# Eight one-hot table lookups instead of three in a recommendation tower

## The chip, the cores and the metric

The kernel runs on one core of one Trainium2 chip. The metric is the device time of one execution in microseconds (us), smaller is better. The profile is of one execution; its span runs from the first to the last instruction. Engines are called PE (TensorE), PEld (its weight loads), DVE (VectorE), ACT (ScalarE), POOL (GpSimd) and SP (SyncE); SPq is the queue from which SP issues its DMAs.

## The reference

```python
e  = jnp.stack([tbl_f[ids[:, f]] for f in range(26)], axis=1)     # 1024 x 26 x 32
x1 = einsum('bik,bjk,hij->bhk', e,  e, W1) + b1[None, :, None]    # W1: 128 x 26 x 26
x2 = einsum('bik,bjk,hij->bhk', x1, e, W2) + b2[None, :, None]    # W2: 128 x 128 x 26
z  = sum over k of concat([x1, x2], axis=1)                       # 1024 x 256
h  = relu(concat([z, dense_ctx], axis=1) @ W_top1 + b_top1)       # 272 -> 512
h  = relu(h @ W_top2 + b_top2)                                    # 512 -> 256
y  = h @ W_top3                                                   # 1024 x 1
```

All is float32. Of the 26 tables eight have 1,000 rows (tables 0, 3, 7, 8, 11, 12, 17 and 23); the others have 1,250, 12,500 or 125,000. A row has 32 numbers. The sum over k makes the two layers functions of products of pairs of fields of one sample, so the kernel works with sums over k of triples of fields, and folds the two weight tensors once, at the start, into small matrices over pairs.

## The kernel before

The 1024 samples are worked off in eight tiles of 128 (`TILES`), numbered 0 to 7. A sample sits at one of 32 places r (`R`) in one of four groups q (`Q`); a group has 32 partitions, one for each k. So after its transpose a tile is `feats`, 128 partitions by 26 fields by 32 places. There is a copy in SBUF (`feats`) and one in PSUM (`feats_ps`). A tile has two halves of 16 places.

**POOL** issues one indirect DMA for each field of a tile (L405): it fetches 128 rows of 32 numbers into `rows`. Tiles 0 to 2 gather all 26 fields, tiles 3 to 7 (called late) the 23 that are not in `HOT` (L53). The order within a tile is that of `GROUPS` (L50): fields 15 to 25, 9 to 14, 4 to 8, 0 to 3. The gather of tile t+2 may start when the ids are there, which SP loads (`load_ids`, L345) after DVE has transposed all of tile t.

**The hot fields** (0, 3 and 8) of the five late tiles, 640 samples, are looked up by matrix products. For a table, DVE writes a one-hot matrix of 125 partitions by 8 chunks by 640 samples from the broadcast ids (`make_one_hot`, L457, eight instructions at L466). There is one buffer for it, and after the first each call waits until PE is done with the one before. PE multiplies the table by it (`hot`, L748, 32 products that the trace shows as 64 at L755), and ACT keeps the result, 128 by 160, in `hot_feats` (`keep_hot`, L867). Table 0 is done during the start of the kernel, table 1 and 2 of the list ahead of tiles 1 and 2 on each engine. In a late tile DVE copies each hot field into `feats` and `feats_ps` (L519, L520).

**DVE** in a tile (`tile`, L512): transposes each group (L479 to `feats`, L480 to `feats_ps`), multiplies pairs of fields (`products`, L483, at L488) into `pairs` of half 0 and half 1, and copies fields 0 to 8 into `blocks` (L504), a block-diagonal operand. It signals `pairs_made` once for each half. Half h of `pairs` may be overwritten when PE has filled the banks of that half of the tile before (`half_free`). After tile t it runs `add_dense` for tile t-1.

**ACT** in a tile: keeps z of the tile before (L882, L883), drains twelve PSUM fills into `sums` (L874), does the relus of the tile before in between (L887, L892), and then makes fields 9 to 25 of `blocks` for the next tile (`make_blocks`, L861, at L856), half 0 and then half 1.

**PE** in a tile (`tile`, L737): twelve fills (`sums_fill`, L673, at L683, 128 products in the trace), with the first hidden layer of the tile before after the third fill (L718, L719), then its second (L726), then z2 (L692, first 52 products, then 18 that wait for SP's packed sums), the output of the tile before (L733), and z1 (L697 to L701). Fill 0 waits for `blocks_made` and `pairs_made` of half 0, fill 6 for those of half 1. For tile 0 there is one dense product (L654) between the fills and z.

**SP** issues the loads at the start (three hot tables at L340 among them), then the packing of the weights (L356, L375), then in each tile `load_ids` and `move_sums` (L359), which packs the sums when ten fills are drained.

Each engine's order is fixed by this program text; an instruction that waits holds back all that stands behind it on its engine. The waits that the steps below speak of are these:

```python
            def make_one_hot(i):
                ...
                if i:
                    dve.wait_ge(hot_made, i)
```

## Time and profile before

| what | us |
|---|---|
| median of 3 runs | 290.86 (288.88 to 291.48) |
| span of the profiled execution | 287.1 |
| PE busy in it | 249.1 |
| DVE busy | 195.2 |
| POOL busy | 186.8 |
| ACT busy | 141.2 |
| POOL's gathers, L405, 193 of them | 185.2 |
| PE's fills, L683, 1,024 products | 107.1 |
| ACT's column copies, L856, 68 of them | 47.9 |
| DVE's column copies, L504, 112 of them | 31.8 |
| DVE's one-hot writes, L466, 24 of them | 11.8 |

The median of the runs is 3.8 us above the span of the profiled execution, which holds no time outside the first and last instruction. Busy times of engines overlap. What matters is which of them the others wait for in each stretch: PE's twelve fills of a tile can't start before DVE's products and ACT's column copies of that tile, and those can't before the gathers have landed.

### The profile page before, as it was taken

The numbers are of one execution on the slowest core, as the hardware profiler recorded it, in microseconds if no ns is written. First come the engines' busy times: TensorE is split into PE (matmuls) and PEld (weight loads), VectorE is DVE, ScalarE is ACT, GpSimd is POOL, SyncE is SP. The second block draws the span as 40 slices with busy tenths as digits, with TensorE's granted clock in tenths as the row PEclk, the third lists the DMA queues.
The fourth block names the chain that finished last, engine by engine and source line by source line (L and its number), as shares of the span: only waits on it lengthen the run. The fifth ranks groups of instructions, "written<-read, shape, count | busy, mean of one in ns | idle before, by whom it ended". The sixth has DMA issues, their size and how long they took to land.

```text
span 287.1 us, 6274 instructions
## 1 busy us (share of the span) xinstructions
PE 249.1 (87%) x2233; PEld 230.1 (80%) x2233; DVE 195.2 (68%) x932; ACT 141.2 (49%) x264; POOL 186.8 (65%) x200
## 2 busy tenths in 40 slices
PE   1999765997899849998499989988998499999996
PEld 0465455997899839997499989987998499999996
DVE  3899859965994579609974799469808976694001
ACT  0777797474344442538135825563437235825402
POOL 6777777777777777777777777777777777300000
PEclk9999995999999986999779999999999689999999
DMA  5950011111101110111100210111011001100000
GB/s 142 356 174 12 14 17 35 21 32 35 17 13 30 34 18 14 17 31 33 16 14 16 45 23 15 26 38 16 14 29 33 14 14 14 43 3 0 18 21 3
DMA packets 13405, 10.45 MB, mean 36 GB/s; under 512 B 5370, under 2 KB 11955, under 8 KB 13381
## 3 DMA queue, kind: packets, MB, share of 16 engines
q1 hardware_dynamic: 7205, 6.97, 8.4%
q0 software_dynamic: 6176, 3.17, 7.1%
q8 instruction: 14, 0.23, 0.4%
q14 instruction: 10, 0.08, 0.1%
HBM read 7.84 MB, written 0.00 MB: 27 GB/s over the span
## 4 chain that ended last, share of the span: by engine, by line
POOL 54%; issue 18%; PE 17%; DMA 4%; DVE 3%; SPq 2%; ACT 0%; POOLq 0%
POOL rows L405 54%; PE banks L683 9%; PE banks L692 4%; DMA rows<-in_tbl,idx 2%; DVE pairs L488 2%; SPq L356 2%; DMA sums<-sums 1%; DVE blocks L504 1%; PE banks L718 1%; PE banks L726 1%; PE banks L719 1%; DMA idx<-in_ids 1%; PE banks L828 1%; PE banks L733 0%; PE banks L820 0%
## 5 line engine op out<-in xcount | busy, mean ns | idle before, releaser
L405 POOL DMA_INDIRECT rows<-in_tbl,idx x193 | 185.2, 960 | 59.6 <-issue 58.5
L683 PE MATMUL banks<-blocks,pairs 128*87 128x64 f32 (+1 forms) x1024 | 107.1, 270 | 20.8 <-DVE pairs L488 15.0
L683 PEld LDWEIGHTS banks<-blocks,pairs 128*87 128x87 f32 (+1 forms) x1024 | 105.4, 186 | 22.4 <-issue 22.2
L488 DVE TENSOR_TENSOR pairs<-banks,feats 128x176 f32<-128x176 f32 (+10 forms) x512 | 98.7, 314 | 2.0 <-PE banks L683 1.4
L874 ACT ACTIVATE sums<-banks 121x432 f32<-121x432 f32 (+1 forms) x96 | 52.0, 550 | 61.0 <-PE banks L683 61.0
L692 PE MATMUL banks<-sums,wr_mem 121*128 121x128 f32 (+3 forms) x560 | 66.2, 276 | 6.8 <-DMA sums<-sums 6.8
L692 PEld LDWEIGHTS banks<-sums,wr_mem 121*128 121x128 f32 (+3 forms) x560 | 63.8, 192 | 9.0 <-DMA sums<-sums 8.4
L856 ACT ACTIVATE blocks<-feats 32x272 f32<-32x272 f32 (+2 forms) x68 | 47.9, 704 | 13.5 <-DVE banks L480 12.6
L479 DVE STREAM_TRANSPOSE feats<-rows 128x352 f32<-128x352 f32 (+4 forms) x32 | 12.0, 374 | 52.6 <-DMA rows<-in_tbl,idx 52.6
L504 DVE COPY blocks<-banks 32x80 f32<-32x80 f32 (+1 forms) x112 | 31.8, 284 | 1.6
L670 PE MATMUL banks<-s,wr_mem 128*128 128x361 f32 x52 | 16.2, 473 | 0.0
L455 DVE TENSOR_TENSOR u_mem<-u_mem 128x54 f32<-128x54 f32 (+24 forms) x103 | 15.6, 223 | 0.8 <-ACT u_mem L851 0.2
L670 PEld LDWEIGHTS banks<-s,wr_mem 128*128 128x128 f32 x52 | 10.0, 195 | 7.2 <-issue 1.6
L643 DVE TENSOR_SCALAR h_sb<-banks,vectors_sb 128x128 f32<-128x128 f32 x2 | 0.7, 352 | 20.6 <-PE banks L823 20.5
L654 PE MATMUL banks<-dense_sb,wt_d 128*128 128x512 f32 x16 | 9.3, 721 | 6.0 <-DMA dense_sb<-in_dense_t 6.0
L851 ACT ACTIVATE u_mem<-banks 128x361 f32<-128x361 f32 x26 | 12.3, 473 | 3.5 <-PE banks L670 0.2
L726 PE MATMUL banks<-h_sb,wt_sb 128*128 128x128 f32 x112 | 13.8, 276 | 0.0
L726 PEld LDWEIGHTS banks<-h_sb,wt_sb 128*128 128x128 f32 x112 | 13.1, 192 | 0.0
L887 ACT ACTIVATE h_sb<-h_sb 128x512 f32<-128x512 f32 x7 | 4.4, 629 | 15.3 <-DVE h_sb L549 15.3
L466 DVE TENSOR_SCALAR one_hot<-hot_idx,row_sb 125x640 f32<-125x640 int32 x24 | 11.8, 563 | 0.0
L718 PE MATMUL banks<-z_sb,wt_z 128*128 128x128 f32 x56 | 11.5, 287 | 0.0
L480 DVE STREAM_TRANSPOSE banks<-rows 128x352 f32<-128x352 f32 (+4 forms) x32 | 11.2, 349 | 0.0
(62 smaller groups left out, 147.3 us busy)
## 6 DMA issues: line engine op xcount, KB each, us to landing
rows<-in_tbl,idx POOLq DMA_INDIRECT x193, 2.4
wr_mem<-in_w_t SPq DMA_DIRECT2D x2, 832.0 KB, 7.7
hot_idx<-in_hot_ids SPq DMA_DIRECT2D x3, 320.0 KB, 8.4
sums<-sums SPq DMA_DIRECT2D x8, 102.5 KB
wt_z<-in_wt SPq DMA_DIRECT2D x1, 512.0 KB, 8.9
wt_sb<-in_wt SPq DMA_DIRECT2D x1, 512.0 KB, 10.4
cross<-sums SPq DMA_DIRECT2D x8, 49.5 KB
hot_table<-in_tbl SPq DMA_DIRECT2D x3, 125.0 KB
```

The lines of the kernel that those rows point to most:

```text
L405: pool.indirect_dma_start(rows[t % 2][:, f * K:(f + 1) * K], None, tables[f], bass.IndirectOffsetOnAxis(ap=idx[t % 2][:, f:f + 1], axis=0) ...
L455: return dve.tensor_tensor(to, to, part, ALU.add)
L488: return dve.tensor_tensor(pairs[h][:, :, row:row + n].rearrange("p r w -> p w r"), feats_ps[:, bs, rs], feats[:, a:a + 1, rs].broadcast_t ...
L504: dve.tensor_copy(blocks[h][part, :, 1 + fs.start:1 + fs.stop, q].rearrange("p r f -> p f r"), feats_ps[part, fs.start:fs.stop, rs])
L670: pe.matmul(banks[:, U_RING[j % len(U_RING)], 0:US], w2_sb[:, j, :], s1[:, :], start=True, stop=True).then_inc(u_made, 1)
L683: last = pe.matmul(banks[0:ROWS[c], RING[k % 3], (r - r0) * width:(r - r0 + 1) * width], pairs[h][:, r % RH, at_row:at_row + ROWS[c]], blo ...
L692: last = pe.matmul(z_ps[:, 1, :], wr[0:n, unit, :], sums[0:n, unit, :], start=(unit == Z2_UNITS[0][0]), stop=(unit == Z2_UNITS[1][-1]))
L718: pe.matmul(h1_ps[:, m, :], wt1_z[:, 0, ms], z_sb[:, 0, :], start=True, stop=False)
L726: last = pe.matmul(h2_ps[:, m, :], wt2_sb[:, c, m * P:(m + 1) * P], h1_sb[:, c, :], start=(c == 0), stop=(c == TOP1 // P - 1))
L851: act.activation(u_mem[:, j, :], banks[:, U_RING[j % len(U_RING)], 0:US], ACT.Copy).then_inc(u_kept, 1)
L856: last = act.activation(blocks[h][part, :, 1 + lo:1 + hi, q].rearrange("p r f -> p f r"), feats[part, lo:hi, h * RH:(h + 1) * RH], ACT.Copy)
L874: act.activation(sums[0:ROWS[c], UNIT0[c]:UNIT0[c] + COLS[c], r0 * Q:(r0 + RPB[c]) * Q].rearrange("w c (r q) -> w c r q", q=Q), banks[0:RO ...
```

## The change

The fields are reordered (`ORDER`), so that the eight hot tables are fields 1 to 8: tables 0, 3, 7, 8, 11, 12, 17 and 23. Ids, the two weight tensors and the list of tables are permuted on the host in the same way. A late tile gathers the fields 15 to 25, 9 to 14 and 0, which is 18.

The one-hot matrix has two buffers, and the second, the hot tables and `hot_feats` lie in `u_mem`, whose first use ends with the weights' transposes. So nothing hot happens ahead of tile 0 any more. The ids have three slots. On DVE four one-hot matrices are made ahead of tile 1 and four ahead of tile 2. PE does the products 0 and 1 after tile 0's fills, 2 and 3 after its z, 4 and 5 within tile 1 after `hidden2`, 6 and 7 after tile 1. All go to bank 6, so a product waits until ACT has kept the one before. ACT keeps 4 to 7 in tile 1 before it makes the columns of tile 2. SP loads the eight tables after the weights are packed, and five rows of ids between the ids and the moves of the sums of tiles 0 and 1.

In a late tile DVE copies the eight hot fields at once (two instructions), makes no columns, and starts with the products of group 2; ACT makes all 26 fields' columns, and waits for `all_made` for it.

```diff
-HOT = (0, 3, 8)
+ORDER = (2, 0, 3, 7, 8, 11, 12, 17, 23, 9, 13, 16, 18, 20, 24, 1, 4, 5, 6, 10, 14, 15, 19, 21, 22, 25)
+HOT = range(1, 9)
+HOT_SLOTS = 3
+HOT_BEFORE = (0, 4, 8)
...
+        one_hot = [sb("one_hot", [P, HOT_CHUNKS, Q * HOT_N])[:, :, :],
+                   u_flat[:, 0:HOT_CHUNKS * Q * HOT_N].rearrange("p (c n) -> p c n", c=HOT_CHUNKS)]
...
-        HOT_BANKS = (4, 6, 6)
+        hot_ps = banks[:, 6, 0:HOT_N]
...
             def load_hot_ids(i):
+                if i >= HOT_SLOTS:
+                    sp.wait_ge(hot_ready, i + 1 - HOT_SLOTS)
...
+            for i, f in enumerate(HOT):
+                sp.dma_start(hot_tables[0:size, i, :, :],
+                             tables[f].rearrange("(p c) k -> p c k", c=HOT_CHUNKS)).then_inc(
+                                 hot_tables_loaded, 16)
+            load_ids(0, 0)
+            load_hot_ids(HOT_SLOTS)
+            move_sums(0, 0)
+            load_hot_ids(HOT_SLOTS + 1)
+            load_ids(0, 1)
+            for i in range(HOT_SLOTS + 2, len(HOT)):
+                load_hot_ids(i)
+            move_sums(0, 1)
...
             def make_one_hot(i):
...
+                if i == 1:
+                    dve.wait_ge(bank_filled, TURNS)
+                if i >= 2:
+                    dve.wait_ge(hot_made, i - 1)
...
+                if late:
+                    hot = hot_feats[:, :, bass.ds(g * (2 * R) + (t - HOT0) * R, R)]
+                    dve.tensor_copy(feats[:, HOT.start:HOT.stop, :], hot)
+                    dve.tensor_copy(feats_ps[:, HOT.start:HOT.stop, :], hot).then_inc(feats_made[2], 1)
+                    half_free(0)
+                    dve.wait_ge(feats_made[2], g * 2 + (t + 1))
+                    make_rows(0, 2, columns=False)
+                    rows_of(0)
+                    make_rows(0, 0)
+                    rows_of(1)
+                    make_rows(0, 1)
+                    rows_of(3)
+                    make_rows(0, 3, columns=False).then_inc(pairs_made, 1)
+                    half_free(1)
+                    for n in (2, 0, 1, 3):
+                        last = make_rows(1, n, columns=False)
+                    last.then_inc(pairs_made, 1)
+                    return
...
-            make_one_hot(0)
...
             for t in range(1, HOT0):
-                if t < len(HOT):
-                    make_one_hot(t)
+                for i in range(HOT_BEFORE[t - 1], HOT_BEFORE[t]):
+                    make_one_hot(i)
                 tile(0, t)
...
             for k in range(len(FILLS)):
                 sums_fill(0, 0, k)
             pe.wait_ge(dense_kept, len(DENSE_PARTS) - 1)
+            hot(0)
+            hot(1)
             dense_part(len(DENSE_PARTS) - 1)
             pe.wait_ge(weights_moved, 16 * (len(PACKS) + 1))
             z(0, 0)
             z_rest(0, 0)
+            hot(2)
+            hot(3)
             pe.wait_ge(top_loaded, 16 * 2)
+            tile(0, 1, hots=(4, 5))
+            hot(6)
+            hot(7)
+            tile(0, 2)
...
+                if late:
+                    act.wait_ge(all_made, g * 2 + (t + 1))
+                for h in range(HALVES):
+                    columns(h, 0 if late else MID0, FIELDS).then_inc(blocks_made, 1)
...
+            keep_hot(0)
+            keep_hot(1)
             keep_dense(len(DENSE_PARTS) - 1)
+            keep_hot(2)
+            keep_hot(3)
             make_blocks(0, 1)
+            tile(0, 1, hots=(4, 5, 6, 7), late=False)
+            tile(0, 2)
```

## Rows read from the trace of the kernel before

**Rows 1.** The page: busy time of each engine, and the chain that ended last.
```profile
PE 249.1 (87%) x2233; PEld 230.1 (80%) x2233; DVE 195.2 (68%) x932; ACT 141.2 (49%) x264; POOL 186.8 (65%) x200
POOL 54%; issue 18%; PE 17%; DMA 4%; DVE 3%; SPq 2%; ACT 0%; POOLq 0%
```

**Rows 2.** Groups by form, POOL's gathers: busy us, mean ns | idle before, releaser.
```profile
L405 POOL DMA_INDIRECT rows<-in_tbl,idx x193 | 185.2, 960 | 59.6 <-issue 58.5 <-DMA idx<-in_ids 1.1
```

**Rows 3.** Timeline of PE: start us, duration us, line, what, count [idle before <- releaser].
```profile
60.31 1.04 PE L654 MATMUL banks<-dense_sb,wt_d 128*128 128x512 f32 x2
...
68.89 2.27 PE L692 MATMUL banks<-sums,wr_mem 128*128 128x128 f32 x18 [1.66 <-DMA sums<-sums]
...
71.76 2.38 PE L755 MATMUL banks<-one_hot,hot_table 125*32 125x160 f32 x64
74.99 3.13 PE L683 MATMUL banks<-blocks,pairs 128*121 128x108 f32 x32 [0.85 <-issue]
...
90.95 5.97 PE L692 MATMUL banks<-sums,wr_mem 121*128 121x128 f32 x52
...
108.27 5.24 PE L683 MATMUL banks<-blocks,pairs 128*121 128x108 f32 x32 [4.58 <-issue]
...
140.34 5.89 PE L683 MATMUL banks<-blocks,pairs 128*121 128x108 f32 x32 [4.00 <-DVE pairs L488]
...
169.37 3.06 PE L683 MATMUL banks<-blocks,pairs 128*121 128x108 f32 x32
...
194.82 0.39 PE L701 MATMUL banks<-cross,wr_mem 117*128 117x128 f32 x2
196.59 3.15 PE L683 MATMUL banks<-blocks,pairs 128*121 128x108 f32 x32 [1.38 <-DVE pairs L488]
...
226.76 5.71 PE L683 MATMUL banks<-blocks,pairs 128*121 128x108 f32 x32 [3.98 <-DVE pairs L488]
...
255.02 1.84 PE L683 MATMUL banks<-blocks,pairs 128*121 128x108 f32 x16
```

**Rows 4.** Timeline of DVE around tile 1, same columns.
```profile
51.84 3.78 DVE L466 TENSOR_SCALAR one_hot<-hot_idx,row_sb 125x640 f32<-125x640 int32 x8
55.55 0.53 DVE L479 STREAM_TRANSPOSE feats<-rows 128x352 f32<-128x352 f32 x1
...
60.94 0.38 DVE L479 STREAM_TRANSPOSE feats<-rows 128x192 f32<-128x192 f32 x1 [2.32 <-DMA rows<-in_tbl,idx]
...
69.05 0.34 DVE L479 STREAM_TRANSPOSE feats<-rows 128x160 f32<-128x160 f32 x1 [2.81 <-DMA rows<-in_tbl,idx]
...
72.08 0.31 DVE L479 STREAM_TRANSPOSE feats<-rows 128x128 f32<-128x128 f32 x1 [0.34 <-DMA rows<-in_tbl,idx]
...
81.90 4.06 DVE L466 TENSOR_SCALAR one_hot<-hot_idx,row_sb 125x640 f32<-125x640 int32 x8
```

**Rows 5.** ACT: keeping a hot product; columns for tile 1, then the 26-field form.
```profile
L869 ACT ACTIVATE hot_feats<-banks x3: 304/304/304, 33.9 to 103.8; 128x160 f32<-128x160 f32 x3
...
61.98 5.74 ACT L856 ACTIVATE blocks<-feats 32x272 f32<-32x272 f32 x8
...
L856 ACT ACTIVATE blocks<-feats 32x416 f32<-32x416 f32 x4 | 3.9, 964 | 0.1
```

**Rows 6.** Stretches where PE is idle; the column after POOL's is the granted clock.
```profile
103.75:108.27 4.52, 0.00 (x1) 0.04 (x1) 3.15 (x16) 0.84 (x3) 3.49 (x4) 0.73 0.12 18
136.30:140.34 4.04, 0.04 (x2) 0.01 (x1) 3.92 (x21) 0.72 (x3) 3.09 (x4) 0.96 0.12 16
```

**Rows 7.** SP's queue: the hot tables at the start, and ids in a quiet stretch.
```profile
7.71 3.92 SPq L340 DMA_DIRECT2D hot_table<-in_tbl  x3
...
50.02 0.47 SPq L349 DMA_DIRECT2D idx<-in_ids  x1
```

**Rows 8.** Timeline of POOL: a gather beside DVE's one-hot writes, and one after them.
```profile
51.80 1.13 POOL L405 DMA_INDIRECT rows<-in_tbl,idx  x1 [0.30 <-issue]
...
56.05 0.94 POOL L405 DMA_INDIRECT rows<-in_tbl,idx  x1 [0.30 <-issue]
```

More of the change, by code:

```diff
@@ L56 @@
 HOT_CHUNKS = 8
+HOT_SLOTS = 3
+HOT_BEFORE = (0, 4, 8)
 GATHERED = [[f for f in fs if f not in HOT] for fs in GROUPS]
-assert HOT0 % 2 and all(fs == list(range(fs[0], fs[-1] + 1)) for fs in GATHERED) and len(HOT) <= HOT0
+assert sorted(ORDER) == list(range(FIELDS)) and HOT0 % 2 and not GATHERED[2] and GATHERED[3] == [0]
 def triangle(n, first=0):
@@ L270, in dlrm_tower @@
         folds = sem("folds")
-        hot_ids_loaded = [sem("first_hot_ids_loaded"), sem("more_hot_ids_loaded")]
+        row_loaded = sem("row_loaded")
+        hot_ids_loaded = [sem(f"hot_ids_loaded{slot}") for slot in range(HOT_SLOTS)]
         hot_tables_loaded = sem("hot_tables_loaded")
@@ L376, in _ @@
                          wr[0:REST_ROWS, REST_UNIT, :]).then_inc(weights_moved, 16)
-            for t in range(2):
-                load_ids(0, t)
-                move_sums(0, t)
+            for i, f in enumerate(HOT):
+                size = tables[f].shape[0] // HOT_CHUNKS
+                sp.dma_start(hot_tables[0:size, i, :, :],
[9 more added lines that the diff above has]
+            move_sums(0, 1)
             with sp.Fori(1, LOOPS) as g:
@@ L515, in tile @@
                 dve.wait_ge(blocks_made, g * (2 * HALVES) + HALVES * t)
-                if late:
-                    for i, f in enumerate(HOT):
-                        hot = hot_feats[:, i, bass.ds(g * (2 * R) + (t - HOT0) * R, R)]
-                        dve.tensor_copy(feats[:, f, :], hot)
-                        dve.tensor_copy(feats_ps[:, f, :], hot)
                 def rows_of(n):
@@ L735, in output, with tile @@
                 last.then_inc(y_made, 1)
-            def tile(g, t):
+            def tile(g, t, hots=()):
                 for k in range(len(FILLS)):
@@ L743, in tile @@
                 hidden2(g, t - 1)
+                for i in hots:
+                    hot(i)
                 z(g, t)
@@ L768, in _ @@
             pe.wait_ge(u_kept, FIELDS)
-            hot(0)
             pe.wait_ge(ident_made, 1)
@@ L773, in _ @@
             for k in range(TURNS):
-                if RING[k % 3] == HOT_BANKS[0] and k < 3:
-                    pe.wait_ge(hot_kept, 1)
                 if k >= 3:
@@ L791, in _ @@
             z_rest(0, 0)
+            hot(2)
+            hot(3)
             pe.wait_ge(top_loaded, 16 * 2)
-            for t in range(1, HOT0):
-                if t < len(HOT):
-                    hot(t)
-                tile(0, t)
+            tile(0, 1, hots=(4, 5))
+            hot(6)
+            hot(7)
+            tile(0, 2)
             with pe.Fori(HOT0 // 2, LOOPS) as g:
@@ L897, in keep_y, with tile @@
                 act.activation(y_sb[:, bass.ds(g * (2 * P) + t * P, P)], y_ps, ACT.Copy).then_inc(y_kept, 1)
-            def tile(g, t):
+            def tile(g, t, hots=(), late=True):
                 keep_z(g, t - 1)
@@ L906, in tile @@
                 keep_h2(g, t - 1)
-                make_blocks(g, t + 1)
+                for i in hots:
+                    keep_hot(i)
+                make_blocks(g, t + 1, late)
                 keep_y(g, t - 1)
@@ L915, in _ @@
             columns(0, MID0, FIELDS)
-            keep_hot(0)
             for k in range(TURNS):
@@ L932, in _ @@
                 drain(0, 0, k)
+            keep_hot(0)
+            keep_hot(1)
             keep_dense(len(DENSE_PARTS) - 1)
+            keep_hot(2)
+            keep_hot(3)
             make_blocks(0, 1)
-            for t in range(1, HOT0):
-                if t < len(HOT):
-                    keep_hot(t)
-                tile(0, t)
+            tile(0, 1, hots=(4, 5, 6, 7), late=False)
+            tile(0, 2)
             with act.Fori(HOT0 // 2, LOOPS) as g:
@@ L971 @@
     x = {name: np.asarray(a) for name, a in inputs.items()}
-    ids = x["ids"].reshape(TILES, R, Q, FIELDS).transpose(0, 2, 1, 3).reshape(BATCH, FIELDS)
+    order = list(ORDER)
+    ids = x["ids"][:, order].reshape(TILES, R, Q, FIELDS).transpose(0, 2, 1, 3).reshape(BATCH, FIELDS)
     hot_ids = ids.reshape(TILES, Q, R, FIELDS)[HOT0:, :, :, list(HOT)].transpose(3, 1, 0, 2).reshape(len(HOT), -1)
@@ L994 @@
     out = nc.dram_tensor("out_y", (1, BATCH), F32, kind="ExternalOutput").ap()
-    tables = [aps.pop(f"tbl_{f}") for f in range(FIELDS)]
+    tables = [aps.pop(f"tbl_{f}") for f in ORDER]
     dlrm_tower(nc, tables=tables, out=out, **aps)
```

49 lines of the change are left out of this document (23 added, 26 removed).

## The prediction, made before the changed kernel ran

> **What bounds the kernel now.** I read the page first [rows 1]. PE is busy 87% of the span, yet the chain that ended last runs 54% through POOL's gathers and 17% through PE. So POOL sets the pace and PE is close behind. A gather takes 0.96 us with 0.30 us of issue before it, 1.26 us in all [rows 2]; a late tile of 23 costs 23 x 1.26 = 29.0 us.
>
> Then the timeline of PE [rows 3]. The first fill of tiles 1 to 7 starts at 74.99, 108.27, 140.34, 169.37, 196.59, 226.76 and 255.02; the mean of the six steps is 30.0 us. Tile 4 shows what PE needs when nothing is late: from 169.37 to about 195.05, where z1 is through, 25.7 us, its short wait for SP's packed sums included. Ahead of tiles 2, 3 and 6 PE idles 4.0 to 4.6 us, and its first 32 products then take 5.2 to 5.9 us instead of 3.1. In the idle stretches the granted clock goes from 1.0 to half, 2.4 to 1.2 GHz [rows 6]: a mean of 0.73 over 4.52 us says half speed for 2.4 us of it, 0.96 over 4.04 us for the last 0.3 us. Slow starts make tile 3 last 29.0 us and tile 6 28.3 us where 25.7 would do: 3.3 and 2.6 us each. From tile 7's first fill to the end of the span it is 287.1 - 255.0 = 32.1 us, all PE-bound.
>
> **Late tiles after the change.** POOL issues 18 gathers, 18 x 1.26 = 22.7 us, less than PE's 25.7 us. DVE loses 16 column copies a tile and six small copies, and gains two of 256 elements, which I bound by the 32-element kind at 0.2 us and the transpose of 352 elements at 0.53 us [rows 4]; either is hidden, since tile 1's work on DVE was 81.90 - 55.55 - 5.47 = 20.9 us, less than 25.7, and becomes less. ACT makes all 26 columns in 8 x 0.96 = 7.7 us instead of 5.74 [rows 5]. That starts some 16.5 us after a tile's first fill (the relu behind `hidden2`, whose place is 90.95 - 74.99 = 16.0 us into a tile [rows 3]), so half 0 is ready at about 21 and half 1 at 25. Both are before PE needs them at 25.7 and 33. SP loads the ids of tile t+2 behind `move_sums`; POOL then starts about 10 us before its rows are needed, so this is hidden too. From tile 2 on PE is the bound: tiles 2 to 6 cost 5 x 25.7 = 128.5 us, and the tail 32.1 us. In the kernel before the same stretch, 108.27 to 287.1, takes 178.8; after it 160.6, plus what the clock takes. **This gains 18.2 us, if tile 2 starts no later than now.**
>
> **It starts later, and DVE's order says by how much.** All times are on the old trace's clock; T1 and T2 are the first fills of tiles 1 and 2.
>
> 1. DVE is done with tile 0 at 51.84 [rows 4]. No one-hot write runs beside the first gathers now. A gather beside one takes 0.16 to 0.19 us more [rows 8], and two of tile 0's were: 0.3 us earlier, 51.5. PE's last fill of tile 0 ends at 60.0 instead of 60.3.
> 2. A one-hot matrix costs 3.71 us (51.84 to 55.55) to 4.06 [rows 4]; I take 3.9. Two are written by 59.3.
> 3. The third waits for hot product 0, which now stands behind tile 0's fills, where before it was done ahead of tile 0: 60.0 + 2.45 (71.76 to the copy behind it, 2.38 plus the signal [rows 3]) = 62.45. DVE idles 3.1 us. Then two more: 70.25.
> 4. Tile 1 up to the products of half 0 is 74.99 - 55.55 = 19.4 us less three waits for gathers of 5.47 in sum = 14.0 us [rows 3, 4]. All rows have landed by 72.1, so it runs through: **T1 = 84.2, 9.2 us later than now.** ACT's columns for tile 1 stand behind its fourth `keep_hot`. PE's hot 0 and 1 with ACT's 0.3 between [rows 5] end at 65.2; the dense product and z take 71.76 - 60.31 - 1.66 = 9.8 us, to 75.0; hot 2 and 3 end at 80.3. ACT's half 0 is ready at 80.6 + 2.9 = 83.5. So DVE is last, by under 1 us.
> 5. PE idles 84.2 - 80.3 = 3.9 us ahead of T1, just what makes the clock fall in half of the old cases.
> 6. DVE ends tile 1 with `add_dense` at 84.2 + 6.9 (81.90 - 74.99 [rows 3, 4]) = 91.1 and writes one-hot 4 and 5 by 98.9. One-hot 6 waits for hot product 4, at T1 + 16.0 + 2.45 = 102.7 (I take 103.0, as `hidden1` waits a little for z, which ACT keeps after the columns of tile 1). Then 7.8 us for two and 14.0 us for tile 2's half 0: **T2 = 124.8**, and 127.0 if tile 1 begins at half clock (+2.6, of which 0.4 was that wait).
> 7. PE meanwhile: hot 5 to 105.8, z and output 9.4 (the 9.8 less the dense product's 0.9, and four more at 0.11, the pitch of the 52 in 5.97 us [rows 3]), hot 6 and 7 with a copy between 5.2, to 120.5. It idles 4.3 us, so tile 2 begins at half clock: +2.6 us (bounds 0 and 3.3).
>
> The sum: T2 of 124.8 to 127.0, + 2.6, + 128.5, + 32.1 = 288.0 to 290.2 us of span. The middle, 289.1, is 2.0 us above the old 287.1. So 14 to 16 us of the 18 are given back by T2's delay of 16.5 to 18.7 us, and tile 2's slow start was there before too. With the 3.8 us that the runs' median lies above the span: **292.9 us**.
>
> Break-even is T2 = 287.1 - 32.1 - 128.5 - 2.6 = 123.9.
>
> **Costs that the trace doesn't show.** Eight table loads are issued after the packing, from about 50.0. Three at the start took 3.92 us in a queue that was full, and a load in quiet takes 0.47 [rows 7]: 8 x 0.47 = 3.8 us to 8 x 1.3 = 10.5 us. PE wants them at 60.0. At the low end they are there; at the high end, with 2 to 8 us to land, PE's first hot product, and with it everything from step 3 on, is 2 to 8 us late. I take nothing, since the queue is quiet by then. The five rows of ids each wait for a DVE step that is over early; the last goes out at about 95 and is needed at 107. The packing of tile 0's sums is issued at its old time or up to 2 us later and is needed 6 us later than before. Nothing.
>
> The gathers beside one-hot writes lengthen by 0.17 us [rows 8]; 24 instead of 9 such make 2.6 us on POOL, hidden by DVE's 9 to 16 us of delay. Here the Trainium skill would have it otherwise (SBUF — State Buffer, Who interferes with whom): a DVE instruction in a two-port mode and GpSimd's descriptor writing lock each other out for the whole instruction. The trace agrees that they meet, with 1.13 us against 0.94, but not that one stands still.
>
> **The rivals.**
>
> *A. The clock stays up or DVE is a little quicker.* The waits in steps 3 and 6 swallow six of the eight one-hots, so only small terms are left: no slow start ahead of T1 or T2 gives 285.4, with 3.71 us a one-hot 284.6 and some us less if DVE's second stretch runs closer. In time 287 to 289. For it: 3.9 us of idle is at the border. Against it: two borders must both hold. Faster than 288.0 in time: 0.15.
>
> *B. The tables come late.* Each us late is one us; 2 to 8 us make 291 to 297 of span, 295 to 301 in time. For it: 1 MB within 10 us beside gathers, and PE waits for all eight before the first product. Chance 0.15.
>
> *C. POOL is locked out while DVE writes one-hots.* Then eight matrices cost POOL 8 x 3.9 = 31 us, tile 2's last gather lands at 105 + 28 = 133 instead of 105, DVE's last group of tile 2 comes some 11 us after it would, and the end is at about 300 of span, 304 in time. Rows 8 speak against it: the lengthening is a sixth. Chance 0.03. By the rule of the Trainium skill named above this would be the case.
>
> *D. PE's own work is the bound all through*, DVE keeping up. Then T2 = 60.0 + 9.8 + 8 products at 2.6 (20.8) + 25.7 = 116.3 or so, and the end at 116.3 + 160.6 = 276.9, 281 in time. It needs DVE's 31 us of one-hots to fit into waits, but the trace has only 5.5 us of waits in tile 1 [rows 4], and two new waits for products stand in the way. Chance 0.04, within A's.
>
> **How the numbers follow.** The forecast, steps 1 to 7 with one or two slow starts, has 0.65 and gives 291.8 to 294.0, to which an error of some 2 us in DVE's stretches belongs. A and D together 0.17, B 0.15, C 0.03. About 1% is what a measurement of this kernel can tell from no change, so the borders are 288.0 and 293.8. Of the forecast's 0.65 about 0.42 lies below 293.8 and 0.23 above; B and C are above, with 0.03 of B below. Faster 0.17, within 1% 0.45, slower 0.38. The range reaches into A and B: 286.5 to 298.5.
>
> **What the profile would show.** Right: POOL done at about 225 and with waits for ids, no long wait of DVE for gathers after tile 0, first fills at about 84, 125 to 127, and then every 25.7 us; PE idle about 4 us ahead of tiles 1 and 2 with the wait put down to DVE's products; DVE idle at 59 and at 99 for a hot product. Wrong: a first hot product after 61 (B), gathers of 1.3 us and more beside one-hot writes (C), a late tile that lasts over 26.5 us (then ACT's 26 columns or DVE's new order is not hidden), or tile 2 starting before 120.

## The result, and the profile after

| | median of 4 runs, us | range, us | ratio to before, 95% interval |
|---|---|---|---|
| before | 291.17 | 288.88 to 291.75 | |
| changed | 293.85 | 293.36 to 295.51 | 1.0153 [1.0106, 1.0201] |

The changed kernel is slower by 1.5%. Its profiled execution took 293.69 us, of which the span is 291.9; so 1.8 us lie around the span. Now and then an execution takes over 1.5% longer than the quickest of its kernel; the medians hold such executions, the ratios don't.

The page of the changed kernel, busy time of each engine, then the chain that ended last, then POOL's gathers (busy us, mean ns | idle before):

```profile
PE 256.7 (88%) x2553; PEld 236.8 (81%) x2553; DVE 188.4 (65%) x862; ACT 153.6 (53%) x269; POOL 166.4 (57%) x175
...
PE 56%; DVE 9%; POOL 9%; DMA 9%; SPq 9%; issue 5%; ACT 2%; POOLq 0%
...
L423 POOL DMA_INDIRECT rows<-in_tbl,idx x168 | 164.8, 981 | 62.8 <-issue 53.6
```

Against [rows 1, 2]: 25 gathers fewer, and 20 us less of POOL's time. The chain is now 56% PE, where it was 54% POOL. What the change is for has happened. Yet the span grew by 4.8 us. The timeline of PE shows where (start us, duration us, line, what, count [idle before <- releaser]); it answers to [rows 3]:

```profile
47.95 13.51 PE L711 MATMUL banks<-blocks,pairs 128*121 128x108 f32 x128 [6.59 <-DVE pairs L507]
...
63.77 3.60 PE L787 MATMUL banks<-one_hot,u_mem 125*32 125x160 f32 x64 [2.31 <-issue]
...
88.93 4.64 PE L711 MATMUL banks<-blocks,pairs 128*121 128x108 f32 x32 [3.81 <-DVE pairs L507]
...
105.95 2.38 PE L787 MATMUL banks<-one_hot,u_mem 125*32 125x160 f32 x64
...
123.56 2.38 PE L787 MATMUL banks<-u_mem 125*32 125x160 f32 x64 [0.52 <-ACT u_mem L903]
...
129.89 4.64 PE L711 MATMUL banks<-blocks,pairs 128*121 128x108 f32 x32 [3.94 <-ACT blocks L888]
...
157.22 3.06 PE L711 MATMUL banks<-blocks,pairs 128*121 128x108 f32 x32
...
183.01 3.06 PE L711 MATMUL banks<-blocks,pairs 128*121 128x108 f32 x32
...
259.80 1.84 PE L711 MATMUL banks<-blocks,pairs 128*121 128x108 f32 x16
```

Tile 1 starts at 88.93 (before 74.99), tile 2 at 129.89 (before 108.27), each after almost 4 us without work. Then come the steps 27.3, 25.8, 25.7, 25.8 and 25.2 us, with no idle ahead of a tile, and the tail of 32.1 us. So from tile 2 on the kernel takes 162.0 us in place of 178.8: 16.8 us gained. Ahead of it 21.6 us are lost. The difference is the 4.8 us.

DVE's one-hot matrices in its timeline, the same columns, answering to [rows 4]:

```profile
57.80 3.86 DVE L485 TENSOR_SCALAR u_mem<-hot_idx,row_sb 125x640 f32<-125x640 int32 x8
67.41 4.07 DVE L485 TENSOR_SCALAR one_hot<-hot_idx,row_sb 125x640 f32<-125x640 int32 x8 [5.75 <-PE banks L787]
...
108.51 4.09 DVE L485 TENSOR_SCALAR one_hot<-hot_idx,row_sb 125x640 f32<-125x640 int32 x8 [4.52 <-PE banks L787]
```

The third matrix waits 5.75 us and the seventh 4.52 us for a hot product to free one of the two buffers. The granted clock (the column after POOL's) in the idle stretch ahead of tile 1, in tile 1's first fills, and in hot product 0:

```profile
85.05:88.93 3.88, 0.07 (x5) 0.03 (x1) 3.78 (x20) 3.69 (x7) 2.97 (x4) 0.96 0.26 57
88.93:93.60 4.67, 4.67 (x34) 4.67 (x35) 4.59 (x25) 3.68 (x7) 3.45 (x5) 0.66 0.39 122
63.77:67.30 3.53, 3.53 (x64) 3.03 (x64) 0.00 (x0) 0.00 (x0) 2.69 (x3) 0.64 0.21 51
```

At full clock (2.4 GHz) the first 32 products take 3.06 us and a hot product 2.38. With means of 0.66 and 0.64, so at half clock (1.2 GHz) for about two thirds of the stretch, they took 4.64 and 3.60. Last, SP's queue, the eight tables in one row:

```profile
51.84 4.58 SPq L387 DMA_DIRECT2D u_mem<-in_tbl  x8
```

They were all issued by 56.42. Hot product 0 began at 63.77, 2.3 us after the fills of tile 0 ended at 61.4, though its one-hot matrix was ready at 57.8. The last landing of a table that the trace has is at 63.68.

### The profile page after: what moved, and what is told of

It is laid out like the page before. It is cut to its first block, busy times and chain, and to the rows that moved or that the text cites. A ratio compares the mean times of both kernels' runs of the same rounds, so it can differ in the third digit from the quotient of the medians.

```text
span 291.9 us, 6844 instructions
## 1 busy us (share of the span) xinstructions
PE 256.7 (88%) x2553; PEld 236.8 (81%) x2553; DVE 188.4 (65%) x862; ACT 153.6 (53%) x269; POOL 166.4 (57%) x175
## 4 chain that ended last, share of the span: by engine, by line
PE 56%; DVE 9%; POOL 9%; DMA 9%; SPq 9%; issue 5%; ACT 2%; POOLq 0%
PE banks L711 31%; PE banks L720 9%; POOL rows L423 9%; SPq L364 9%; DMA sums<-sums 7%; DVE pairs L507 5%; PE banks L787 5%; PE banks L746 2%; PE banks L747 2%; DVE u_mem L485 1%; PE banks L761 1%; PE banks L754 1%; DMA rows<-in_tbl,idx 1%; DVE one_hot L485 1%; ACT sums L908 1%
## 5 line engine op out<-in xcount | busy, mean ns | idle before, releaser
L423 POOL DMA_INDIRECT rows<-in_tbl,idx x168 | 164.8, 981 | 62.8 <-issue 53.6
L711 PE MATMUL banks<-blocks,pairs 128*87 128x64 f32 (+1 forms) x1024 | 101.0, 261 | 14.3 <-DVE pairs L507 10.4
L711 PEld LDWEIGHTS banks<-blocks,pairs 128*87 128x87 f32 (+1 forms) x1024 | 100.0, 178 | 15.1 <-issue 10.9
L888 ACT ACTIVATE blocks<-feats 32x416 f32<-32x416 f32 (+2 forms) x68 | 58.5, 861 | 1.5 <-DVE banks L499 0.7
L581 DVE TENSOR_TENSOR h_sb<-banks,h_dense 128x512 f32<-128x512 f32 x7 | 4.8, 692 | 40.3 <-PE banks L747 40.3
L903 ACT ACTIVATE u_mem<-banks 128x160 f32<-128x160 f32 x8 | 2.4, 304 | 39.2 <-PE banks L787 39.2
L485 DVE TENSOR_SCALAR one_hot<-hot_idx,row_sb 125x640 f32<-125x640 int32 x32 | 16.3, 578 | 10.3 <-PE banks L787 10.3
L485 DVE TENSOR_SCALAR u_mem<-hot_idx,row_sb 125x640 f32<-125x640 int32 x32 | 15.4, 549 | 0.0
L525 DVE COPY pairs<-banks 128x80 f32<-128x80 f32 (+1 forms) x32 | 8.8, 276 | 8.4 <-PE banks L711 8.1
L498 DVE STREAM_TRANSPOSE feats<-rows 128x352 f32<-128x352 f32 (+4 forms) x27 | 10.0, 372 | 6.4 <-DMA rows<-in_tbl,idx 6.4
```

Source lines behind the costliest of these rows:

```text
L423: pool.indirect_dma_start(rows[t % 2][:, f * K:(f + 1) * K], None, tables[f], bass.IndirectOffsetOnAxis(ap=idx[t % 2][:, f:f + 1], axis=0) ...
L485: last = dve.tensor_scalar(one_hot[i % 2][0:size, c, :], hot_idx[0:size, i % HOT_SLOTS, :], row_sb[0:size, c:c + 1], None, ALU.is_equal)
L711: last = pe.matmul(banks[0:ROWS[c], RING[k % 3], (r - r0) * width:(r - r0 + 1) * width], pairs[h][:, r % RH, at_row:at_row + ROWS[c]], blo ...
L888: last = act.activation(blocks[h][part, :, 1 + lo:1 + hi, q].rearrange("p r f -> p f r"), feats[part, lo:hi, h * RH:(h + 1) * RH], ACT.Copy)
```

## The experiments

The theory, from the two traces: the fewer gathers bring what was forecast for them. Eight one-hot matrices with their products cost more than that, because DVE writes them between tiles 0 and 2, where it sets when tiles 1 and 2 start, and stands still for buffers meanwhile. The 2.8 us by which the span exceeds the forecast's 289.1 should be the late tables and the start of tile 0. The main rival: not DVE but PE's own products, or the 26 columns that ScalarE now makes, are the cost. "Expected" is each time the text written before the run. The ratios are to the kernel before, run on the same chip.

### Fewer gathers, and no further one-hot work

The kernel before, with 18 gathers instead of 23 in each late tile. It leaves out the new rows of five fields, so it only gives the gain without its price:

```diff
+SKIPPED = (2, 5, 6, 7, 14)
-                    for f in GATHERED[n] if late else fs:
+                    for f in [f for f in GATHERED[n] if f not in SKIPPED] if late else fs:
```

> The kernel before, whose late tiles gather 18 fields instead of 23 and put nothing in their place: fields 2, 5, 6, 7 and 14 of tiles 3 to 7 keep the rows of an earlier tile, so this part of the computation is left out. It is the gain without its price. Theory (late tiles are then bound by PE, 25.7 us each, and what the changed kernel loses is all ahead of tile 2): tile 2 starts at about 108 as before, then 5 x 25.7 + 2.6 + 32.1, a span near 271, 16 us below 287.1. Rival (something else in a late tile ends last once the gathers are fewer, for instance DVE's column copies): steps of 27 us and more, a span of 277 or above.

Measured: 275.54 us, ratio 0.9467 [0.9405, 0.9529]; span 277.1. The starts of tiles 2, 3 and 4 in PE's timeline:

```profile
109.63 4.76 PE L684 MATMUL banks<-blocks,pairs 128*121 128x108 f32 x32 [4.46 <-issue]
...
140.75 4.79 PE L684 MATMUL banks<-blocks,pairs 128*121 128x108 f32 x32 [3.65 <-DVE pairs L489]
...
168.34 3.06 PE L684 MATMUL banks<-blocks,pairs 128*121 128x108 f32 x32
```

The gathers alone bring 291.2 - 275.5 = 15.7 us, not the 18.2 of the forecast's gain. The traced execution, at 279.05 us, is the longest of the four; the other three have spans of 272.4 to 274.1, and I had written down 271. The largest miss in the trace is one step: tile 3 still starts 31.1 us after tile 2 (28.3 expected), since its rows are gathered behind tile 2's full 26. From there on the steps are 27.6, 25.65, 25.8 and 25.2. In the changed kernel tile 2 is so late that its successor's rows are there. The one-hot work of five more tables, in the places where it now stands, then costs 293.85 - 275.5 = 18.3 us (about 20 by the two ratios, 1.0153 and 0.9467).

### The tables loaded early

The next runs take single terms of the loss. First the wait of hot product 0:

```diff
-        hot_tables = u_flat[:, TABLES0:HOT_FEATS0].rearrange("p (f c k) -> p f c k", f=len(HOT), c=HOT_CHUNKS)
+        hot_tables = sb("hot_tables", [P, len(HOT), HOT_CHUNKS, K])
+            sp.wait_ge(u_kept, 13)    # the eight table loads follow here, not behind the packing
```

> The changed kernel, with the eight hot tables in memory of their own and loaded from about 20 us on, long before the first product. Theory (the first hot product waited for the tables, 2.3 us, then ran at half clock for 1.2 us more, and DVE's third one-hot and all behind it waited for that product): tile 1 starts 3 to 4 us earlier, tile 2 too, 289.5 to 291 in time against 293.9. Rival (DVE's own work is the bound in this stretch, its waits cost nothing): no change, 293 to 295.

Measured: 290.41 us, ratio 0.9995 [0.9956, 1.0033]; span 288.2. PE's timeline, hot product 0 and the first fills of tiles 1 and 2:

```profile
61.62 2.38 PE L788 MATMUL banks<-one_hot,hot_tables 125*32 125x160 f32 x64
...
85.58 4.64 PE L712 MATMUL banks<-blocks,pairs 128*121 128x108 f32 x32 [3.94 <-DVE pairs L508]
...
126.32 4.44 PE L712 MATMUL banks<-blocks,pairs 128*121 128x108 f32 x32 [3.71 <-ACT blocks L889]
```

Product 0 follows tile 0's fills at once and runs at full clock; tiles 1 and 2 start 3.35 and 3.57 us earlier, and 3.4 us come off the time (4.6 by the two ratios, each good to 0.4% or 0.5%). So the wait for the tables was real. In the first trace of the changed kernel it is 2.3 us of idle, and product 0 took 1.2 us longer since it ran mostly at half clock. The 1.2 us are not always there: in the second trace of the same kernel ("changed again" below, the same time) product 0 came after 2.91 us of idle and took 2.38.

### The first one-hot matrix ahead of the folds

```diff
-HOT_BEFORE = (0, 4, 8)
+HOT_BEFORE = (1, 4, 8)
+            make_one_hot(0)      # at the start, where DVE is idle
```

> The changed kernel, with the first one-hot matrix written at its old place, ahead of DVE's folds, where DVE idles 3.8 us. Theory (DVE's one-hots ahead of tile 1 wait for hot product 0 anyway): DVE idles 9 to 10 us instead of 5.8 before its third one-hot and the time stays within 0.5%. Rival (it is the sum of DVE's one-hot work that delays tile 1): 3.9 us less, 290 in time.

Measured: 294.77 us, ratio 1.0148 [1.0087, 1.0210]. DVE's timeline, the third matrix:

```profile
66.26 4.07 DVE L485 TENSOR_SCALAR one_hot<-hot_idx,row_sb 125x640 f32<-125x640 int32 x8 [8.74 <-PE banks L788]
```

Four us less work for DVE ahead of the third matrix, and the wait for the product grows from 5.75 to 8.74. It's the product that holds the third matrix, not DVE's load: the forecast's step 3 stands.

### PE kept busy ahead of tiles 1 and 2

```diff
+            def filler(n, kept):
+                pe.wait_ge(hot_kept, kept)
+                for _ in range(n):
+                    pe.matmul(banks[:, 6, 2 * P:3 * P], wt2_sb[:, 0, 0:P], wt2_sb[:, 1, 0:P], start=True, stop=True)
+            filler(14, 4)
             tile(0, 1, hots=(4, 5))
             hot(6)
             hot(7)
+            filler(14, 8)
             tile(0, 2)
```

> The changed kernel, with 14 idle products of 128 x 128 on PE, 3.1 us, in each of its two idle stretches ahead of tile 1 and tile 2; their result is not used. Theory (a stretch of 3.8 us idle lets the clock fall to 1.2 GHz, and the first 32 products of a tile then take 4.6 instead of 3.1 us): both tiles start at full clock, 1.6 us less on each, both on the path, 3 us less, about 290.5. Rival (the slow starts are hidden by DVE's later waits): under 1 us less, 293 to 294; products that run into the tile's start would make it later.

Measured: 291.21 us, ratio 1.0034 [1.0000, 1.0067]; span 289.4, mean clock 0.982 where the changed kernel has 0.965. PE's timeline:

```profile
88.37 3.13 PE L711 MATMUL banks<-blocks,pairs 128*121 128x108 f32 x32
...
128.36 3.13 PE L711 MATMUL banks<-blocks,pairs 128*121 128x108 f32 x32 [0.16 <-issue]
```

Both tiles now start at full clock. This gives 2.6 us in all (3.5 by the two ratios), so 1.3 to 1.7 for each slow start, not 2.6 for each as the forecast's steps 6 and 7 have it. The first 32 products are 1.5 us faster each time, but later in each tile PE waits 0.30 and 0.36 us for ScalarE's drains, which it did not before.

### Two matrices moved into tile 2

One-hot 6 and 7 are written after DVE's part of tile 2, with their products inside tile 2.

```diff
-HOT_BEFORE = (0, 4, 8)
+HOT_BEFORE = (0, 4, 6)
+            make_one_hot(6)      # after DVE's tile 2
+            make_one_hot(7)
-            hot(6)
-            hot(7)
-            tile(0, 2)
+            tile(0, 2, hots=(6, 7))
```

> The changed kernel with its last two one-hot matrices written by DVE after tile 2 instead of ahead of it, and their products on PE within tile 2, behind its second hidden layer, instead of ahead of it; all the work stays. Theory (the place is what costs: ahead of tile 2 DVE waits for hot product 4 and PE then for DVE): tile 2 starts at about 121 instead of 130, without idle time and at full clock, PE does 5.8 us more within tile 2, tile 3 starts at about 152 instead of 157, and the time is 288 to 290. Rival (the price is the amount of hot work, wherever it stands): no change, 293 to 295.

Measured: 294.85 us, ratio 1.0171 [1.0113, 1.0228], so no better than the change itself. Tile 2 did start 8.5 us earlier, at 121.42. But one tile on, in DVE's timeline and then PE's:

```profile
143.24 0.29 DVE L546 COPY feats<-u_mem 128x256 f32 x1 [8.44 <-ACT u_mem L903]
```

```profile
155.26 5.88 PE L713 MATMUL banks<-blocks,pairs 128*121 128x108 f32 x32 [3.50 <-ACT blocks L888]
```

My expectation missed this. The late tiles take their hot fields from `hot_feats` with one copy, and that waits for the last `keep_hot`. So product 7 inside tile 2 holds DVE for 8.44 us in tile 3, and the whole gain is given back there. The eighth product is wanted before DVE's tile 3, wherever the matrices are written.

### The late columns back on DVE

```diff
-                    make_rows(0, 2, columns=False)
+                    make_rows(0, 2)
...
-                    columns(h, 0 if late else MID0, FIELDS).then_inc(blocks_made, 1)
+                    columns(h, MID0, FIELDS).then_inc(blocks_made, 1)
```

The other `columns=False` of late tiles go in the same way.

> The changed kernel, with DVE making the columns of fields 0 to 8 of the late tiles again, as in the kernel before, and ACT only the others. Theory (late tiles are bound by PE with 9 us to spare on DVE and some on ACT): late tiles stay at 25.7 us each and the time within 0.5% of 293.9. Rival (giving the columns to ACT is what makes 25.7 possible): late tiles of 27 us and more, 300 or above. Other rival (ACT's longer columns delay something): a shorter time.

Measured: 293.93 us, ratio 1.0147 [1.0096, 1.0198]. PE's timeline, tiles 3 and 4:

```profile
159.10 3.06 PE L711 MATMUL banks<-blocks,pairs 128*121 128x108 f32 x32
...
184.73 3.06 PE L711 MATMUL banks<-blocks,pairs 128*121 128x108 f32 x32
```

The step is 25.6 us, as with ScalarE's columns (25.8). That part of the change costs and brings nothing in the late tiles, for either engine has time over there. This rival falls.

### What was DVE's wait, and what ScalarE's, ahead of tile 2?

In the changed kernel the trace gives ScalarE's columns for half 0, L888, as what tile 2 waited for. ScalarE's timeline shows when they ran, after it had kept hot product 7, and DVE's shows its last pairs:

```profile
126.20 5.66 ACT L888 ACTIVATE blocks<-feats 32x272 f32<-32x272 f32 x8
```

```profile
128.84 3.41 DVE L507 TENSOR_TENSOR pairs<-banks,feats 128x144 f32<-128x144 f32 x16
```

Half 0 is the first four of ScalarE's eight, ready at 129.0 to 129.1, and the first four of DVE's sixteen, ready at 129.8. Tile 2 starts at 129.89. So two chains end within 1 us, and DVE's, not the one that the trace names, is the later. Two edits, each aimed at one chain, and both together, beside the changed kernel once more. The first makes the columns ahead of keeping 6 and 7; the second puts products 4 and 5 behind fills 8 and 11 of tile 1, so that DVE's seventh matrix waits less (on ScalarE `keep_hot` of 4 and 5 moves along with them):

```diff
-                for i in hots:
+                for i in [i for i in hots if i < 6]:
                     keep_hot(i)
                 make_blocks(g, t + 1, late)
                 keep_y(g, t - 1)
+                for i in [i for i in hots if i >= 6]:
+                    keep_hot(i)
```

```diff
+                    if hots and k in (8, 11):
+                        pe.wait_ge(h1_added, g * 2 + t)
+                        hot(4 if k == 8 else 5)
                 hidden2(g, t - 1)
-                for i in hots:
-                    hot(i)
```

> The changed kernel as it is, beside the next three on one chip. Both theories: 1.0% to 2.0% above the kernel before, 293 to 295.

> The changed kernel, with ACT keeping the hot products 6 and 7 after it has made tile 2's columns instead of before. Theory (tile 2 waits for two chains that end within 1 us of each other, DVE's products at 129.9 and ACT's columns at 129.1 on the changed kernel's trace): tile 2 still starts at about 129.9, but hot product 7 runs 3 us later, so PE idles 1 to 2 us instead of 3.9 and keeps its clock; 1.6 us less in all. Rival (the trace names ACT's columns as the releaser, so they alone are the bound): tile 2 starts at 127 or before, 4 us less in all.

> The changed kernel, with hot product 4 behind the ninth fill of tile 1 and 5 behind the twelfth, so that DVE waits less for them before its one-hots 6 and 7. Theory (two chains, as above): DVE starts tile 2 some 3.6 us earlier, but ACT's columns behind the last product stay at 129, so tile 2 starts under 1 us earlier and the time changes by less than 1 us. Rival (DVE's wait for hot product 4 is the whole price there): 3.6 us less.

> Both edits together: products 4 and 5 earlier, and ACT's columns of tile 2 ahead of its last two keeps. Theory (each chain hides the other, so only both together give the start): tile 2 starts at about 126, straight after hot product 7 and at full clock, 4 to 6 us less than the changed kernel, more than the two edits alone in sum. Rival (only one of the chains is real): as much as the better of the two alone.

| | us | ratio to before | tile 2's first fill |
|---|---|---|---|
| changed again | 293.91 | 1.0152 [1.0124, 1.0180] | 129.87 |
| columns first | 294.14 | 1.0133 [1.0099, 1.0168] | 131.10 |
| 4 and 5 earlier | 293.20 | 1.0113 [1.0082, 1.0143] | 129.09 |
| both | 289.71 | 1.0002 [0.9978, 1.0027] | 127.58 |

PE's timeline, one fence for each of the last three, and DVE's last pairs of the same three:

```profile
127.45 3.72 PE L787 MATMUL banks<-u_mem 125*32 125x160 f32 x64 [3.07 <-ACT u_mem L903]
131.10 3.45 PE L711 MATMUL banks<-blocks,pairs 128*121 128x108 f32 x32
```

```profile
129.09 5.88 PE L711 MATMUL banks<-blocks,pairs 128*121 128x108 f32 x32 [3.12 <-ACT blocks L889]
```

```profile
127.58 3.13 PE L711 MATMUL banks<-blocks,pairs 128*121 128x108 f32 x32 [1.22 <-issue]
```

```profile
130.01 3.41 DVE L507 TENSOR_TENSOR pairs<-banks,feats 128x144 f32<-128x144 f32 x16
```

```profile
126.35 3.39 DVE L507 TENSOR_TENSOR pairs<-banks,feats 128x144 f32<-128x144 f32 x16
```

```profile
126.52 3.41 DVE L507 TENSOR_TENSOR pairs<-banks,feats 128x144 f32<-128x144 f32 x16
```

Neither edit alone moves the time by more than the intervals can tell; together they take 4.2 us off. Half 0 of DVE's pairs is ready 1.0 us after the start of each of these lines. Columns first makes hot product 7 wait 3.07 us for ScalarE's `keep_hot`, and it then takes 3.72 us and ends at 131.1; DVE's pairs are there at 131.0. I had expected PE to keep its clock here and to save 1.6 us; it did not. With 4 and 5 earlier DVE is ready at 127.3, and now ScalarE's columns, at 129.05, are what tile 2 waits for. Both together start tile 2 right behind DVE's pairs at 127.5, after 1.22 us of idle and at full clock, which is part of why the two give more than their sum. (Starts in different executions are shifted against each other: from tile 1 to tile 3 the four take 69.1, 69.6, 69.2 and 64.0 us.) That also tells how far the releaser in a trace may be trusted: of two chains that end within 1 us it can name the earlier, and it never says what the others would allow.

### The hot work put into the gaps

From these readings a version that should beat both kernels. The first four tables have memory of their own, and so do the kept features; one-hot 0 is written ahead of the folds, and the products are spread, two of them into the stretch ahead of tile 0, where PE waits anyway. The main lines of the edit:

```diff
-HOT_BEFORE = (0, 4, 8)
+HOT_BEFORE = (2, 4, 7)
+OWN = 4
+            make_one_hot(0)      # ahead of the folds
-            for n in range(2, len(GROUPS)):
-                transpose(0, 0, n)
+            transpose(0, 0, 2)
+            make_one_hot(1)
+            transpose(0, 0, 3)
+            make_one_hot(7)      # after tile 2
+            hot(0)               # PE: ahead of the transposes
...
+            hot(1)               # ahead of tile 0's fills
...
-            tile(0, 1, hots=(4, 5))
+            tile(0, 1, early=(4,), hots=(5,))   # 4 behind fill 8
```

Products 2 and 3 follow tile 0's fills and its z, 6 follows tile 1, and 7 follows fill 8 of tile 2. ScalarE makes the columns of tiles 1 and 2 ahead of keeping products 3 and 6, and two rows of ids are loaded early.

> The changed kernel with all its hot work, laid into idle stretches: one-hot 0 ahead of DVE's folds, one-hot 1 where DVE waits for tile 0's last rows, the products 0 and 1 ahead of tile 0, 2 behind its fills, 3 behind its z, 4 and 7 behind the ninth fill of tiles 1 and 2, 5 behind tile 1's second hidden layer, 6 after tile 1; four tables and the kept features in memory of their own, two rows of ids loaded early. Theory (the price was in waits between DVE and PE, not in the work): tile 1 starts at 77 to 79, tile 2 at 110 to 113, tile 3 28 us later, the span is 273 to 277 and the time 275 to 280, below both kernels. Rival (five more tables cost what they save): 288 or above.

Measured: 278.42 us, ratio 0.9623 [0.9569, 0.9677]; span 275.6. PE's timeline, the first fills of tiles 0 to 3 and of tile 7:

```profile
49.42 14.93 PE L729 MATMUL banks<-blocks,pairs 128*121 128x108 f32 x128 [6.64 <-DVE pairs L522]
...
78.47 3.14 PE L729 MATMUL banks<-blocks,pairs 128*121 128x108 f32 x32
...
112.11 3.13 PE L729 MATMUL banks<-blocks,pairs 128*121 128x108 f32 x32 [1.18 <-issue]
...
140.96 3.06 PE L729 MATMUL banks<-blocks,pairs 128*121 128x108 f32 x32
...
243.56 1.84 PE L729 MATMUL banks<-blocks,pairs 128*121 128x108 f32 x16
```

Tile 1 starts 10.5 us and tile 2 17.8 us earlier than in the changed kernel, with the same eight matrices and products. The version is 3.8%, or 11 us, faster than the kernel before, and 15.4 us faster than the changed kernel. This is the strongest evidence for the theory and against its main rival: PE's products and DVE's matrices are all still there, so it was their places, with the waits and the late tables that belong to them, that cost the change its gain. What each single move brings in this version was not taken apart.

Its tile 0 still fills at half clock at first (14.93 us for 128 products). Fourteen idle products ahead of it, where PE waits 6.64 us, were meant to take that away:

```diff
+            pe.wait_ge(top_loaded, 16 * 2)
             hot(0)
...
             hot(1)
+            for _ in range(14):
+                pe.matmul(banks[:, 7, 0:P], wt2_sb[:, 0, 0:P], wt2_sb[:, 1, 0:P], start=True, stop=True)
             for k in range(len(FILLS)):
                 sums_fill(0, 0, k)
```

> The kernel with its hot work in gaps, with 14 idle products on PE behind hot product 1, ahead of tile 0, where PE idles 6.6 us and the 128 products of tile 0's fills then take 14.9 us; their result is not used. Theory (half of that idle time filled keeps the clock at 2.4 GHz into tile 0, whose fills need 12.2 us at full speed, and the kernel is bound by PE from there to its end): 2 to 2.7 us less than the kernel with its hot work in gaps, 275 to 277. Rival (tile 1 waits for its own gathers, so that tile 0's fills are hidden): no change, 278 to 279.

Measured: 278.00 us, ratio 0.9571 [0.9520, 0.9621], an interval that overlaps the last one; in PE's timeline:

```profile
47.06 12.22 PE L729 MATMUL banks<-blocks,pairs 128*121 128x108 f32 x128 [0.39 <-issue]
...
76.57 4.76 PE L729 MATMUL banks<-blocks,pairs 128*121 128x108 f32 x32 [3.12 <-DVE pairs L522]
```

The fills are 2.7 us faster. But tile 1 waits for DVE all the same, now for 3.12 us, and then starts slowly. Whether anything of the gain is left can't be told from these runs: I had expected 275 to 277, and 278.0 is what the rival gives. In part its reason holds too, for in DVE's timeline of this run tile 1 waits 1.91 and 0.24 us for gathered rows.

## Why the prediction was right, and where it was not

The time (293.85 for 292.9) and the main mechanism came out as forecast: DVE's one-hot writes and their waits for products delay tiles 1 and 2 by more than the gathers save. The verdict, slower by 1.5%, was at 0.38 behind "within 1%" at 0.45. But one term was wrong, the table loads, and the prediction's own sign for rival B, a first hot product after 61, came. Part of the closeness is luck: the offset below was 2.0 us too high and the slow starts were taken too large, which hid most of what the late tables added.

- **The offset between span and time: wrong by 2.0 us.** I added 3.8 us, the old median less the profiled span. Around the changed kernel's span lie 1.8 us. With those, the old profiled execution took about 287.1 + 1.8 = 288.9, the very lowest of the old runs. I had taken a quick execution's span for a typical one. The sum in spans was therefore low by 291.9 - 289.1 = 2.8, and the offset high by 2.0.
- **The late tiles: right.** Steps of 25.8, 25.7, 25.8 and 25.2 us for tiles 3 to 6 against 4 x 25.7, no wait on POOL or ScalarE, and the tail 32.1. POOL's new waits for ids, as forecast, cost nothing. The waits view:

```profile
POOL rows L423 <- DMA idx<-in_ids: 9.2, 4, 3.8
DVE h_sb L581 <- PE banks L747: 40.3, 6, 8.4
DVE one_hot L485 <- PE banks L787: 10.3, 2, 5.8
```

  Sum us, count, longest. DVE now waits for PE in each late tile: PE is the bound.
- **Step 1, tile 0: off by 2.25 us, without effect.** First fill at 47.95, 45.97 in the old trace, where I expected 45.7; the fills ended at 61.4 instead of 60.0. Product 0 waited for the tables behind them, so a tile 0 on time would not have started it earlier. The last section comes back to it.
- **The table loads, taken at nothing: the term that was mis-sized.** The issue took 4.58 us for eight, near the low end of my 3.8 to 10.5. I concluded that the tables would be there at 60.0. They landed 7.3 us after the last issue, at 63.68, and product 0 began at 63.77, 3.8 us later than forecast (2.3 us of it idle behind the late fills). It then took 3.60 instead of 2.38 us, since the clock fell 1 us into it. Together these are the 5.0 us by which the third matrix was late; of the time, the experiment with early tables gives back 3.4. This was rival B at the low end of its range; I gave it 0.15 with the argument that the queue was quiet. Quiet says when a load is issued, not how soon 1 MB lands: loaded from 19.6 us on, in the run with early tables, the eight took as long, 11.5 us from the first issue to the last landing (11.8 here). What sets that time was not tried.
- **Steps 3 and 4: right in kind.** The third matrix waits for product 0 (67.41 for 62.45, which is the point above), and tile 1 starts at 88.93 for 84.2. All of the 4.7 us were there at the third matrix (5.0), and DVE's stretch from there was 0.2 us shorter than forecast.
- **Step 5: right.** 3.81 us of idle ahead of tile 1, and the clock fell.
- **Step 6: right, and near in its length.** From tile 1 to tile 2 it took 41.0 us; the forecast has 40.6 with tile 1 at full clock and 42.8 with a slow start, which it had. DVE idled 4.52 us for hot product 4, and its pairs are the last to be ready for tile 2, as forecast. That ScalarE's columns, behind `keep_hot` of product 7, end only 0.8 us before them was not forecast.
- **The size of a slow start: too large.** I took 2.6 us for each from the old tile 6. The 32 products took 4.64 instead of 3.06 us, 1.6 more, and the run with PE kept busy gives 1.3 to 1.7 each. Tile 2 lasted 27.3 us, not 28.3. That took 1.0 us off the sum.
- **In sum:** 4.7 (tile 1 late) - 0.7 (step 6 against its middle) - 1.0 (slow start of tile 2) - 0.2 (late tiles) = 2.8 us, the whole difference of the spans. One sentence of the prediction doesn't follow from its own numbers: not "14 to 16 us of the 18" are given back. T2's delay of 16.5 to 18.7 us and the slow start of 2.6 are together 0.9 to 3.1 us more than the gain of 18.2, which is what its sum says.
- **Rival A** did not occur: the idle stretches were 3.81 and 3.94 us and the clock fell in both. **Rival C** is refuted, by the gathers beside one-hot writes in POOL's timeline:

```profile
53.99 1.19 POOL L423 DMA_INDIRECT rows<-in_tbl,idx  x1 [0.30 <-issue]
...
55.48 1.11 POOL L423 DMA_INDIRECT rows<-in_tbl,idx  x1 [0.30 <-issue]
...
61.13 0.94 POOL L423 DMA_INDIRECT rows<-in_tbl,idx  x1 [0.30 <-issue]
```

  The first two lie beside such writes and are 0.17 to 0.25 us longer, the third mostly behind them. As in [rows 8] a gather is lengthened by about a fifth, not held for a whole matrix of 3.9 us, and POOL was done at about 230 all the same. The exclusive lock of the Trainium skill (SBUF — State Buffer, Who interferes with whom) for a DVE instruction in a two-port mode stood behind this rival. Whether these one-hot writes use such a mode no row shows, and one of the eight instructions of a matrix lasts only 0.48 us, so these rows neither bear the rule out nor refute it; they refute the price. **Rival D** did not occur in the change, but the version with the hot work in the gaps comes out at a span of 275.6, close to D's 276.9. It isn't D's sum, though: D has all eight products behind tile 0's fills and tile 2 at 116.3, and in this version two stand ahead of tile 0, one within tile 2, and tile 2 starts at 112.11.

## What to carry to other kernels

When work is taken off the engine that sets the pace and a preparation is added ahead of it, ask where the preparation stands: here 15.7 us of gain met 18.3 us of cost, for work that cost 3 to 5 us in other places of the same queues and with its tables loaded early. With two buffers the writer is held by the consumer, so the consumer's place in its own in-order queue decides, and what the consumer itself waits for; moving the writer alone brought nothing here. Where several chains end within a microsecond of each other, take the end time of each from the timelines, edit them together and judge the pair. And take the offset between span and time from an execution that has both.

## What the runs showed of the hardware that was not expected

- **The start-up varies from one execution to the next by 2 to 3 us.** The first fill of tile 0 began at 45.97 in the kernel before and 47.95 in the changed one. It began at 45.77 in the version with DVE's late columns, which is the same up to there, and at 49.42 in the one with the hot work in gaps. Over the 14 traces the 26th gather starts between 36.5 and 38.7. Single gathers near 32 us, beside DVE's folds, take longer in most of them, as this one in POOL's timeline of the changed kernel:

```profile
32.41 2.56 POOL L423 DMA_INDIRECT rows<-in_tbl,idx  x1 [0.30 <-issue]
```

  The usual is 0.94. They are not the whole of it: the trace with the earliest 26th gather has one of 2.01 us as well. What lengthens them wasn't tried and stays open. Of the 4.8 us between the two profiled spans some 1.5 is the quick start of the old execution, and not the change: the run with 18 gathers, whose program is the same up to there, starts tiles 0, 1 and 2 at 47.65, 76.48 and 109.63, so 1.7, 1.5 and 1.4 us later than the old trace. The medians differ by 2.7 us. In the changed kernel, though, a late tile 0 is hidden. With the tables loaded behind the packing, in nine traces, tile 0's first fill begins anywhere between 45.77 and 49.04, and product 0 between 63.62 and 64.90, each time within 0.1 us of the tables' last landing. PE's timeline of the version with DVE's late columns, the earliest tile 0 of them:

```profile
45.77 13.66 PE L711 MATMUL banks<-blocks,pairs 128*121 128x108 f32 x128 [3.13 <-DVE pairs L507]
64.39 4.00 PE L787 MATMUL banks<-one_hot,u_mem 125*32 125x160 f32 x64 [4.96 <-issue]
```

- **What an idle stretch costs PE.** In these traces the clock was at half after 3.12 to 3.94 us of idle ahead of a tile, and not after 0.5 or 1.2. In between, the length of the idle stretch alone doesn't tell: around hot product 0 the clock fell after 2.17 us of idle in one trace and 2.31 in another, 1.0 to 1.3 us into the product, and stayed up through the product after 2.57 and 2.91. The last is the changed kernel once more, in PE's timeline:

```profile
64.33 2.38 PE L787 MATMUL banks<-one_hot,u_mem 125*32 125x160 f32 x64 [2.91 <-issue]
```

  A slow start took 1.4 to 2.8 us (32 products in 4.44 to 5.88 us instead of 3.06), so one size for it, as I had, is too coarse.
